# The filling of a pipelined graph network kernel, as six bodies or as one straight list

**Trace summary.** One profiled execution on the slowest core, in us unless ns is written; L12 is line 12 of the kernel. 1 busy time (PEld: TensorE's weight loads), 2 busy tenths in 40 slices (PEclk: granted clock), 3 DMA queues, 4 the chain that ended last, 5 costly groups with the idle time before them and its releaser, 6 DMA issues. The chain is left out here.

```text
span 1360.9 us, 29772 instructions
## 1 busy us (share of the span) xinstructions
PE 1164.8 (86%) x10214; PEld 687.0 (50%) x10214; DVE 930.7 (68%) x2743; ACT 936.7 (69%) x1931; POOL 874.4 (64%) x843
## 2 busy tenths in 40 slices
PE   2466676999999999999999999999999999975676
PEld 1333344555555546454646464655555555432565
DVE  6766765769585768676868686777674764533897
ACT  3557767777777677777878787877676764442574
POOL 2534547577777677767777777767576666442785
PEclk9777788999999999999999999999999999997899
DMA  6334644253536453654455343444334441100123
GB/s 199 75 65 90 117 78 98 60 112 69 110 71 109 73 109 71 109 72 91 89 83 94 73 92 68 97 77 76 71 71 85 68 91 43 32 16 16 47 92 108
DMA packets 372625, 111.14 MB, mean 82 GB/s; under 512 B 352128, under 2 KB 372352, under 8 KB 372480
## 3 DMA queue, kind: packets, MB, share of 16 engines
q1 hardware_dynamic: 372480, 109.29, 40.8%
HBM read 12.79 MB, written 8.39 MB: 16 GB/s over the span
## 5 line engine op out<-in xcount | busy, mean ns | idle before, releaser
L61 PE MATMUL mid_gate_ps<-mid_aT,w_split 128*128 128x512 f16 x1152 | 259.4, 379 | 6.9 <-ACT mid_r L1187 6.9
L61 PEld LDWEIGHTS mid_gate_ps<-mid_aT,w_split 128*128 128x128 f16 x1152 | 109.2, 98 | 143.0 <-ACT mid_r L1187 15.2
L985 POOL TENSOR_TENSOR mid_prob<-mid_score,mid_prob 128x512 f16<-128x512 f32 x128 | 167.6, 1330 | 11.6 <-ACT mid_prob L1227 11.6
L946 POOL TENSOR_TENSOR mid_rh<-mid_r,mid_rh 128x512 f16<-128x512 f32 x96 | 109.7, 1165 | 97.4 <-ACT mid_rh L1193 97.4
L935 POOL TENSOR_TENSOR mid_new<-mid_new,mid_h 128x512 f32<-128x512 f32 x96 | 121.4, 1283 | 68.7 <-ACT mid_new L1172 68.5
L1218 ACT ACTIVATE mid_score<-mid_score,mid_row_min 128x128 f32<-128x128 f32 x512 | 160.4, 392 | 7.5 <-DVE mid_row_min L735 7.5
L735 DVE CUSTOM_DVE_ANT_0 mid_score<-mid_side_ps,mask_bias 128x128 f32<-128x128 f32 x512 | 113.6, 283 | 34.4 <-issue 16.8
L61 PE MATMUL mid_a_ps<-mid_aT,w_split 128*128 128x512 f16 x576 | 132.4, 379 | 3.8 <-DVE x_res L724 3.8
L61 PE MATMUL mid_gate_ps<-mid_hT,w_split 128*128 128x512 f16 x576 | 133.5, 382 | 0.0
L61 PE MATMUL mid_a_ps<-mid_rh,w_split 128*128 128x512 f16 x576 | 132.3, 379 | 1.1 <-POOL mid_rh L946 0.8
L940 POOL TENSOR_TENSOR mid_hT<-mid_h,mid_hT 128x512 f16<-128x512 f32 x64 | 72.8, 1158 | 88.4 <-ACT mid_hT L1182 88.4
(11 more groups left out here) (165 smaller groups left out, 2653.2 us busy)
## 6 DMA issues: line engine op xcount, KB each, us to landing
x_res<-in_x SPq DMA_DIRECT2D x16, 512.0 KB, 4.3
out<-x_res SPq DMA_DIRECT2D x16, 512.0 KB, 2.9
setup_raw<-in_weights SPq DMA_DIRECT2D x1, 2304.0 KB, 12.5
setup_raw<-in_weights SPq DMA_DIRECT2D x1, 1024.0 KB, 6.7
mid_probT<-mid_prob SPq DMA_TRANSPOSE x64, 4.5
mid_mixedT<-mid_mixed_split SPq DMA_TRANSPOSE x64, 2.6
setup_rows<-in_rows SPq DMA_DIRECT2D x1, 512.0 KB, 5.1
mid_rows<-mid_hT SPq DMA_TRANSPOSE x32, 4.2
```

Source lines behind the costliest of these rows:

```text
L61: last = pe.matmul(out, stationary(a, c), moving(b, c), start=start and c == 0 and n == 0, stop=stop and c == chunks - 1 and n == len(PART ...
L946: pool.tensor_tensor(rh[:, LO, c, :], r[:, c, :], rh[:, HI, c, :], ALU.subtract).then_inc(rh_lo, 1)
L985: pool.tensor_tensor(prob[x.parity][:, LO, heads(h), :], score[x.parity][:, heads(h), :], prob[x.parity][:, HI, heads(h), :], ALU.subtract ...
```

**Old kernel.**

| | before |
|---|---|
| median of 3 runs | 1364.0 us (1364.0 to 1365.33) |
| profiled execution, time and span | 1362.64 us, span 1360.9 us |
| busy over the span: TensorE, VectorE, ScalarE, GpSimd | 1164.8, 930.7, 936.7, 874.4 us |
| mean granted clock of TensorE | 0.957 of full speed |

**Reference program.**

```python
# L0, graph attention, one head
h = x @ W
e = leaky_relu(h @ a1 [:, None] + h @ a2 [None, :]) * mask
h_prime = elu(softmax(e) @ h + beta * h)
# L1, attention with 8 heads, masked by the adjacency
attn = softmax(q @ k.T / sqrt(32) + (1 - adj) * -1e9)
out = (attn @ v) @ Wo + bo
# L2, three gated recurrent steps on h
a_in, a_out = in_mat @ h, out_mat @ h
z = sigmoid(lin([a_in, a_out], w3) + lin(h, u3))
r = sigmoid(lin([a_in, a_out], w4) + lin(h, u3))
h = (1 - z) * h + z * tanh(lin([a_in, a_out], w5) + lin(r * h, u5))
# L3, graph convolution
out = (adj @ x) @ weight + bias
```

**Modification.** The six filling bodies and `fill` are gone. Each engine gets `opening()`, a list without conditions that calls the same pieces in another order, with its waits written out. It does what the bodies -6 to -1 did and some pieces of the bodies 0 and 1 (for instance the norm and the transpose of the first state, and scores of the graphs of group 1); those are left out of the bodies 0 and 1. The rows and the normalised values of L1 for the groups 0 to 3 now lie in the space of rh and new, which nothing else uses before the first recurrent step. The keys of group 0 go to side_ps in place of a_ps. The x of group 2 is asked for ahead of the last of the weights. The set-up of the weights is cut into single pieces that stand between others. Of the long lists only the beginnings are shown, in the order SyncE, VectorE, GpSimd, ScalarE, TensorE.

```diff
...
-            scratch = first("scratch", [P, 2, CHUNKS, FEATURES])
-            spread = first("spread", [P, 3, CHUNKS, P])
+            spread = first("spread", [P, CHUNKS, P])
             bv_split = first("bv_split", [P, 2, CHUNKS, P], F16)
         streams = [Stream(j) for j in range(2)]
         aT = sb("aT", [P, 2, CHUNKS, TOKENS], F16)
...
-        z = sb("z", [P, CHUNKS, TOKENS])
         new = sb("new", [P, CHUNKS, TOKENS])
+        first_full = new[:].rearrange("p c t -> p (c t)").rearrange("p (b f) -> p b f", b=GROUP)
+        first_rows = rh[:].rearrange("p a c (b f) -> p a c b f", b=GROUP)
         a_ps = ps("a_ps", [P, CHUNKS, TOKENS])
         gate_ps = ps("gate_ps", [P, CHUNKS, TOKENS])
...
 
-        def front_of(at):
-            return a_ps if at.ahead_of(3) else side_ps[:, 2:4, :]
+        def front_of(at, name):
+            return a_ps if at.ahead_of(3) and not (name == "k" and at.ahead_of(1)) else side_ps[:, 2:4, :]
...
+        def graph_of(g, b):
+            return Graph(At(0, g), b)
+
         def pipeline(eng, body):
 
-            for d in range(-6, 2):
+            for d in range(2):
                 body(Body(0, d))
             with eng.Fori(1, (GROUPS - 8) // 2) as pairs:
                 body(Body(pairs, 0))
...
+            sp.wait_ge(k.x_in[0], 16)
+            load_x(sp, dram, k, 2, k.x_in[0])
             sp.dma_start(raw[:, 10:RAW_SLOTS, :], weights[:, 10:RAW_SLOTS, :]).then_inc(weights_in, 16)
 
...
+            def opening():
+                turn_fresh(At(0, 0))
+                load(At(0, 3))
+                sp.wait_ge(edge_sum, 1)
+                turn_fresh(At(0, 1))
+                load(At(0, 4))
+                turn_edges(At(0, 0))
+                load(At(0, 5))
+                sp.wait_ge(edge_sum, 2)
+                turn_fresh(At(0, 2))
+                load(At(0, 6))
+                turn_edges(At(0, 1))
+                load(At(0, 7))
+                turn_norm(att, At(0, 0), first_rows, att_hT, att_hT_in)
+                sp.wait_ge(edge_sum, 3)
+                turn_fresh(At(0, 3))
+                turn_edges(At(0, 2))
...
+            def opening():
+                fresh_stats(At(0, 0))
+                edge_constants()
+                fresh_stats(At(0, 1))
+                first_weights()
+                mask_constants()
+                fresh_stats(At(0, 2))
+                edge_max(At(0, 0))
+                front_low(0)
+                edge_mask(At(0, 0))
+                front_low(1)
+                wh_low(At(0, 0))
+                front_low(2)
+                edge_total(At(0, 0))
+                front_low(3)
+                plain_low(0)
+                fresh_stats(At(0, 3))
+                attention_bias()
+                edge_max(At(0, 1))
+                layer_out(At(0, 0))
+                edge_mask(At(0, 1))
+                plain_low(1)
+                fresh_stats(At(0, 4))
+                plain_low(2)
+                edge_total(At(0, 1))
+                normal_stats(At(0, 0))
+                wh_low(At(0, 1))
+                fresh_stats(At(0, 5))
+                layer_out(At(0, 1))
+                rows_low(att, At(0, 0), first_rows, first_full)
+                edge_max(At(0, 2))
+                edge_mask(At(0, 2))
+                normal_stats(At(0, 1))
+                edge_total(At(0, 2))
+                wh_low(At(0, 2))
+                project_low(At(0, 0), "q", q_hi, q_lo, qT, k.bias_q)
...
+            def opening():
+                rstd(gat, At(0, 0))
+                fresh_low(At(0, 0))
+                rstd(gat, At(0, 1))
+                fresh_low(At(0, 1))
+                rstd(gat, At(0, 2))
+                sum_weights(0)
+                sum_weights(1)
+                edge_low(At(0, 0))
+                sum_weights(2)
+                difference_of_weights()
+                fresh_low(At(0, 2))
+                rstd(gat, At(0, 3))
...
+            def opening():
+                normalise(gat, At(0, 0))
+                fresh_high(At(0, 0))
+                front_high(0)
+                act.wait_ge(gat.rows_lo, 1)
+                normalise(gat, At(0, 1))
+                front_high(1)
+                act.wait_ge(gat_hT_in, 16 * 1)
+                fresh_high(At(0, 1))
+                front_high(2)
+                edge_leaky(At(0, 0))
+                front_high(3)
+                act.wait_ge(vectors_in, 16 * 3)
+                wh_high(At(0, 0))
+                edge_exponential(At(0, 0))
+                edge_high(At(0, 0))
+                act.wait_ge(gat.rows_lo, 2)
...
+            def opening():
+                edges(At(0, 0))
+                pe.wait_ge(gat_hT_in, 16 * 1)
+                transformed(At(0, 0))
+                pe.wait_ge(edge_ready, 1)
+                edges(At(0, 1))
+                value_bias()
+                mix_edges(At(0, 0))
+                pe.wait_ge(gat_hT_in, 16 * 2)
+                transformed(At(0, 1))
+                pe.wait_ge(edge_ready, 2)
+                edges(At(0, 2))
+                mix_edges(At(0, 1))
+                pe.wait_ge(gat_hT_in, 16 * 3)
+                transformed(At(0, 2))
+                pe.wait_ge(constants, 1)
+                pe.wait_ge(att_hT_in, 1 * HT_DMAS)
+                project(At(0, 0), "q", q_ready)
+                pe.wait_ge(edge_ready, 3)
+                edges(At(0, 3))
+                project(At(0, 0), "k", k_ready)
+                mix_edges(At(0, 2))
+                pe.wait_ge(q_lo, 1 * CHUNKS)
+                project_v(At(0, 0))
+                pe.wait_ge(q_lo, 1 * CHUNKS)
...
```

More of the change, by code:

```diff
@@ L492, in turn_mixed @@
                                        mixed_split[j][:].rearrange("p a f -> p (a f)")).then_inc(mixedT_in[j], 16)
+            def opening():
[15 more added lines that the diff above has]
+                turn_edges(At(0, 2))
+                turn_edges(At(0, 3))
+                sp.wait_ge(v_ready, 1 * 2)
+                turn_norm(att, At(0, 1), first_rows, att_hT, att_hT_in)
+                sp.wait_ge(edge_sum, 4)
+                turn_fresh(At(0, 4))
+                turn_prob(graph_of(0, 0))
+                turn_prob(graph_of(0, 1))
+                turn_prob(graph_of(0, 2))
+                turn_prob(graph_of(0, 3))
+                turn_mixed(graph_of(0, 0))
+                sp.wait_ge(v_ready, 2 * 2)
+                turn_norm(att, At(0, 2), first_rows, att_hT, att_hT_in)
+                turn_mixed(graph_of(0, 1))
+                turn_mixed(graph_of(0, 2))
+                turn_mixed(graph_of(0, 3))
+                turn_prob(graph_of(1, 0))
+                sp.wait_ge(edge_sum, 5)
+                turn_fresh(At(0, 5))
+                turn_edges(At(0, 4))
+                turn_norm(gru, At(0, 0), streams[0].rows, streams[0].hT, streams[0].hT_in)
+                turn_prob(graph_of(1, 1))
+                turn_mixed(graph_of(1, 0))
+                turn_prob(graph_of(1, 2))
             def body(now):
@@ L498, in body @@
                         settle(sp, s)
-                    turn_norm(att, now.front, att_rows, att_hT, att_hT_in)
+                    turn_norm(att, now.front, first_rows if now.opening else att_rows, att_hT, att_hT_in)
                 if now.scored_last():
@@ L503, in body @@
                     turn_mixed(now.mixed_last())
[L504 to L508, removed]
+                if now.start and not now.opening:
                     st = streams[now.g.parity]
@@ L527, in body @@
                     turn_prob(now.scored(1))
-                if now.mid and not now.filling:
+                if now.mid:
                     turn_edges(now.mid)
@@ L533, in body @@
                     turn_state(now.before[2])
-                if now.fresh and not now.filling:
+                if now.fresh:
                     turn_fresh(now.fresh)
@@ L537, in body @@
                     turn_prob(now.scored(2))
+            opening()
             pipeline(sp, body)
@@ L686, in layer_out, with rows_low @@
                 dve.scalar_tensor_tensor(xg, y[:], 0.0, xg, ALU.max, ALU.add).then_inc(x_relu, 1)
-            def rows_low(norm, at, rows):
+            def rows_low(norm, at, rows, full=full):
                 for c in range(CHUNKS):
@@ L779, in renorm @@
                     stats(gru, now.late, b)
[L781 to L832, removed]
@@ new lines, in opening @@
+            def opening():
[34 more added lines that the diff above has]
+                project_low(At(0, 0), "q", q_hi, q_lo, qT, k.bias_q)
+                rows_low(att, At(0, 1), first_rows, first_full)
+                edge_max(At(0, 3))
+                edge_mask(At(0, 3))
+                project_low(At(0, 0), "k", k_hi, k_lo, kT, k.bias_k)
+                layer_out(At(0, 2))
+                mask(graph_of(0, 0), 0)
+                mask(graph_of(0, 0), 1)
+                v_low(At(0, 0))
+                edge_total(At(0, 3))
+                mask(graph_of(0, 1), 0)
+                mask(graph_of(0, 1), 1)
```

(212 more changed lines are left out.)

304 lines of the change are left out of this document (140 added, 164 removed).

**Outcome.** New time over old: 0.9853, so faster.

| | before | after |
|---|---|---|
| median | 1364.66 us (4 runs, 1364.0 to 1366.04) | 1343.45 us (4 runs, 1341.42 to 1351.49) |
| ratio, 95% interval | | 0.9853, 0.9821 to 0.9885 |
| profiled execution, span | 1360.9 us | 1349.6 us |
| mean granted clock of TensorE | 0.957 | 0.960 |

The kernel became 21 us faster. Its four runs range over 10 us, by one of 1351.49 us; this is the profiled one, so its span shows only 11.3 us of gain. The four of the kernel before range over 2 us, but 17 others of it over 6 us (1362.21 to 1368.3). The page gives nearly the same work as before (TensorE 1160.6 us busy, VectorE 924.7, ScalarE 936.2, GpSimd 875.1).

What follows compares the result with a forecast made beforehand. VectorE was taken to bound the opening: 20 + 111.5 / 0.85 = 151 us instead of 190, 39 us less; minus 7 us lost, 32 us gained. 1364 - 32 = 1332 us, range 1314 to 1351.

Steps and rivals of the forecast that it cites:

- Order, not work, is what the opening lacks: Before the recurrent steps: no engine is full over 190 us, each waits behind another; a new order gains 32 us.
- The separate buffers let the two turns of a group go side by side: In the opening: attention rows separated from the first layer's, so a group's two turns no longer exclude each other; no own size.
- VectorE is the bound, 85% busy behind the first 20 us: In the opening: VectorE's remaining 111.5 us at 85% busy end it at 151 us instead of 190, 39 us less.
- 7 us are lost: At the opening's end: 7 us off the 39 for group 0's norm and transpose and first bodies hardly filling TensorE.
- 32 us gained, all on the path: Opening into loop: the 32 us gain reaches the total time whole, as the TensorE-full loop merely starts earlier.
- the range: Whole kernel: predicted time between 1314 and 1351 us.
- the likeliest case: Whole kernel: predicted 1332 us, from 1364 less 32 us; faster by over 0.2% was given 0.91.

**Why the prediction was right in direction, and where its sum missed.**

The main cause of the outcome: the new order of the pieces ends the opening 25 to 29 us earlier (the first transpose out of the recurrent steps is issued at 200.3 and 197.1 us in two traces, in place of 225.7 us), and the loop behind it, unedited, takes 8 us of that back at its jumps. With the loop written out in both kernels the change is worth 1357.75 - 1327.52 = 30.2 us; with the loop it is worth 1364.66 - 1343.45 = 21 us.

- "Order, not work, is what the opening lacks": right. The same number of instructions on TensorE and VectorE was done in 165 us instead of 190 us, and VectorE's idle time behind the first 20 us fell from 58.5 to 34.7 us. Of the waits that the forecast named, GpSimd's for the moments of the incoming groups, 37.9 us, went nearly away, and VectorE's for ScalarE fell from 21.6 to 3.7 us; TensorE's for the transposed group stayed (24.8 and 25.9 us). It left out one that was longer than these last two, ScalarE's for VectorE, which fell from 29.9 to 7.5 us.
- "The separate buffers let the two turns of a group go side by side": as a gain of its own, wrong. With the buffers alone in the kernel before it took 1366.85 us against 1364.61 us (ratio 1.0012, 0.9999 to 1.0025). That the new list needs them is read off its order; no run has that list with shared buffers.
- "VectorE is the bound, 85% busy behind the first 20 us": the engine was right, the share too high. It was 110.29 of 145 us, 76%, and this put the end of the opening at 165 us and not at 151 us. About 7 us more of VectorE work, put into the first half or the second half of the opening, made the kernel 6.0 us slower in both cases (with the loop written out). So the pieces that this work stood ahead of are in the path, also where VectorE is busy two thirds of the time; the rest are waits in a chain that its own pieces belong to.
- "7 us are lost since the first step needs norm and transpose of group 0's state at the chain's end, and since the steps behind it hardly fill TensorE": neither reason held. That transpose moved from 189.27 to 139.37 us, 50 us earlier, and the first matmul of the step came 28 us after it, at 167.15 us. It waits for TensorE's list, in which the pieces of group 1 and of later groups stand ahead of the step; the last of them, at 166.71 us, had waited 1.99 us for VectorE. Behind the start of the step TensorE was busy 72% of the time both before (35.83 of 50 us) and after (37.35 of 52 us), so nothing was lost there. The allowance took up, by luck, half of the 14 us by which the share of 85% was too good.
- "32 us gained, all on the path, since the loop behind it is a full TensorE that starts earlier": this is the step that failed. The gain of the opening came near the 32 us, in part by that luck (25.4 and 28.6 us in two traces against one of the kernel before, 30.2 us between the medians of the written-out kernels). But the loop did not simply start earlier. Across its two jumps the time between the state transposes was 55.59 and 55.33 us before, and 60.01 and 59.80 or, in another execution, 57.94 and 58.22 us after; written out it is 50.3 and 50.9 us in both kernels. The loop costs the kernel before 6.9 us and the changed one 14.7 us. Behind the jump VectorE stood for a second time, for 3.7 to 4.2 us, before the low part of v, with nothing the profile shows to wait for, and TensorE's next matmuls stood behind it. TensorE, idle meanwhile, also lost clock: twelve matmuls behind the jump took 3.62 us in the kernel before, 4.44 and 3.14 us in two traces of the changed one, and 2.75 us with the loop written out. The Trainium skill, "Runtime: NRT & Kernel Launch", section "Instruction fetch mechanics", has a taken branch out of the window of instructions at hand as such a stall, and the trace agrees: in each of these gaps a packet of an instruction queue starts, and VectorE goes on 1.73 to 1.79 us behind it. In the trace before, a gap of 4.57 us marked "issue" ahead of VectorE's first piece behind the jump was there to be seen; the forecast had no term for it. Why a second gap came with the new list is open.

The time, 1343.45 us, lay inside the range, 11.5 us above the likeliest case. About 8 us of that are the loop (14.7 us less 6.9), about 2 us the opening (30.2 us and not 32), and the rest is the difference between one set of runs of the same kernel and the next (1343.45 and 1342.22 us for the changed one).

**What to carry to other kernels.**

A fill phase in which no engine is above 70% busy can be a matter of order, as it was here; ask what the busiest engine's pieces wait for. The list that interleaves the groups brought that engine to 76% here and not to the 85% hoped for. An idle engine isn't one with slack: 7.0 us of work added to it where it was busy 66% of the time made the kernel 6.0 us longer. When code ahead of a loop is changed, look at the jumps of the loop too, by milestones that repeat in each round: here a loop of three rounds cost 7 us with one prologue and 15 us with another, and writing it out gave them back.

**What the runs showed of the hardware that was not expected.**

A jump back of the loop costs 4.4 to 5.3 us in one kernel and 7.3 to 9.7 us in another with the same loop body, over the 50.3 and 50.9 us of the same stretches written out. Its price is idle engines and a lower granted clock of TensorE behind them: over the 16 us around the first jump the clock was 1.00 written out, 0.89 in the kernel before and 0.80 and 0.89 in two traces of the changed one. Whether the loop also carries the variation of the times is not shown: the changed kernel's range over 10 us in its first four runs, 4 us in the next four and 2 us when written out, but the kernel before, with its smaller cost at the jump, ranges over 6 us in 17 runs and over 4 us in eight when written out.
